# Second convolution layer: identity products on TensorE ahead of the energies

## What was changed

TensorE issues products of the bf16 identity with itself, 512 columns each, ahead of its wait for the gated values of a pair: six for pair 0, four for each of the others. They go into the bank that the energies of that pair then overwrite. Ahead of the staggered part TensorE also waits once for the bf16 identity, which VectorE makes at the start of the program.

```diff
+            def fill(bank, n):
+
+                for _ in range(n):
+                    pe.matmul(bank, identb[:], identb[:, None].to_broadcast([P, 4, P]), start=True, stop=True)
+
             def energies1(p):
+                fill(bank(p, 1), (6, 4, 4, 4)[p])
                 pe.wait_ge(m["vd"], p + 1)
                 for b in range(2):
                     for c in range(2):
...
             in_step((projections, energies, transposes, fused, projections1(0), projections1(1), keys1))
+            pe.wait_ge(s_id, 1)
             staggered(((energies1, 0), (transposes1, 2), (attended1, 3), (tokens, 4)))
```

## The program it belongs to

```python
def _L1_conv_ref(x, Wq, bq, Wk, bk, Wv, bv, Ws, bs, We, be):
    Q = jnp.einsum('oc,bcn->bon', Wq, xf) + bq[:, None]        # 64 rows
    K = jnp.einsum('oc,bcn->bon', Wk, xf) + bk[:, None]
    gate = jax.nn.sigmoid(jnp.mean(Q * K, axis=1, keepdims=True))
    V_dw = (jnp.einsum('oc,bcn->bon', Wv, xf) + bv[:, None]) * gate
    Qs = jnp.einsum('oc,bcn->bon', Ws, xf) + bs[:, None]       # 16 rows
    Ke = jnp.einsum('oc,bcn->bon', We, xf) + be[:, None]       # 16 rows
    energy = jnp.einsum('bcn,bdn->bcd', V_dw, Qs)
    attention = jax.nn.softmax(energy, axis=-1)
    Vout = jnp.einsum('bcd,bdn->bcn', attention, Ke)
    return x + Vout.reshape(b, c, h, w)
```

## Baseline

| what | value |
|---|---|
| time, median of 3 | 599.46 us |
| profiled execution: its own time / its span | 600.38 us / 598.6 us |
| TensorE busy, share of the span | 481.3 us, 80% |
| VectorE busy, share of the span | 411.4 us, 69% |
| mean granted TensorE clock | 0.79 |
| last keys' product (L364) ends | 51.11 us |
| TensorE idle before the first energies (L370), longest | 1.86 us |
| TensorE idle before the second energies | 0.65 us |
| first energies (L370, one pair, 8 records), from 52.96 us | 1.16 us |
| keys' bias (L216) starts / lasts | 69.15 us / 1.98 us |
| last moments of VectorE (L208) start / last | 71.69 us / 0.38 us |
| first instructions of the next stage | 72.36 us |
| VectorE waits for TensorE between 50 and 70 us: L521, L508 | 2.3 us, 1.5 us |

### Its profile

One profiled execution on the slowest core, in us unless ns is written; L12 is line 12 of the kernel. 1 busy time (PEld: TensorE's weight loads), 2 busy tenths in 40 slices (PEclk: granted clock), 3 DMA queues, 4 the chain that ended last, 5 costly groups with the idle time before them and its releaser, 6 DMA issues. The chain is left out here.

```text
span 598.6 us, 9974 instructions
## 1 busy us (share of the span) xinstructions
PE 481.3 (80%) x3062; PEld 386.4 (65%) x3062; DVE 411.4 (69%) x1117; ACT 259.5 (43%) x538; POOL 288.5 (48%) x273
## 2 busy tenths in 40 slices
PE   8898884879667999999436999998956897876742
PEld 4685573859643899989435888887746455654431
DVE  4828659998877458544268588889887875555534
ACT  4623233300310764445144688888832034333314
POOL 3093638879434777776312111111121177777750
PEclk9997877998758999999755555556555799889985
DMA  6000060000460121212320000000005012112226
GB/s 235 2 0 2 20 262 0 1 1 1 158 194 18 50 54 49 54 50 54 86 77 1 1 2 0 1 0 0 2 0 142 0 45 53 54 50 54 52 59 193
DMA packets 26507, 31.06 MB, mean 52 GB/s; under 512 B 3105, under 2 KB 21538, under 8 KB 26338
## 3 DMA queue, kind: packets, MB, share of 16 engines
q1 hardware_dynamic: 21474, 20.29, 10.4%
q0 software_dynamic: 4992, 10.23, 6.5%
HBM read 20.16 MB, written 10.36 MB: 51 GB/s over the span
## 5 line engine op out<-in xcount | busy, mean ns | idle before, releaser
L1112 POOL DMA_INDIRECT xg<-rows_in,idx x78 | 76.4, 979 | 36.4 <-issue 20.1
L1118 POOL DMA_INDIRECT rows_out<-yo,idy x78 | 76.8, 984 | 29.4 <-issue 17.1
L1170 ACT ACTIVATE hraw<-ps 128x512 f32<-128x512 f32 (+1 forms) x78 | 38.3, 491 | 79.4 <-PE ps L1278 79.4
L1481 DVE TENSOR_TENSOR hidden<-ps,hidden 128x512 fp32r<-128x512 f32 (+1 forms) x78 | 43.3, 555 | 42.3 <-ACT hidden L1177 42.3
L1299 PE MATMUL ps<-wHL,hidden 128*128 x234 | 69.7, 349 | 0.6 <-DVE hidden L1481 0.4
L1302 PE MATMUL ps<-wHL,hidden 128*128 x234 | 54.4, 232 | 0.0
L1489 DVE TENSOR_REDUCE yo<-ps 128x128 f32<-128x256 f32 x78 | 32.6, 419 | 24.6 <-DMA rows_out<-yo,idy 13.5
L1163 ACT ACTIVATE xa<-ps 128x128 fp32r<-128x128 f32 x78 | 21.9, 281 | 61.6 <-PE ps L1264 61.6
L1299 PEld LDWEIGHTS ps<-wHL,hidden 128*128 128x128 f32 x234 | 44.7, 191 | 3.6 <-issue 1.5
L1302 PEld LDWEIGHTS ps<-wHL,hidden 128*128 128x128 f32 x234 | 45.2, 193 | 0.0
L1605 POOL CAST vp<-v3f 128x256 bf16<-128x256 f32 x8 | 3.6, 451 | 84.9 <-ACT s L1636 84.9
(11 more groups left out here) (292 smaller groups left out, 1328.5 us busy)
## 6 DMA issues: line engine op xcount, KB each, us to landing
wraw<-in_ex SPq DMA_DIRECT2D x2, 2048.0 KB, 10.0
rows_in<-both SPq DMA_DIRECT2D x8, 512.0 KB, 6.2
both<-rows_out SPq DMA_DIRECT2D x16, 256.0 KB, 4.3
wraw<-in_ex SPq DMA_DIRECT2D x1, 3072.0 KB, 10.9
w<-in_pack SPq DMA_DIRECT2D x1, 1582.0 KB, 8.5
xg<-rows_in,idx POOLq DMA_INDIRECT x78, 2.6
rows_out<-yo,idy POOLq DMA_INDIRECT x78, 2.3
xs<-in_x SPq DMA_DIRECT2D x4, 256.0 KB, 4.9
```

The costliest lines, as they stand in the source:

```text
L1112: pool.indirect_dma_start(xg[:, j % NXG, :], None, xs_d[:], bass.IndirectOffsetOnAxis(idx[:, j:j + 1], 0)).then_inc(ld[j % NXG], 16)
L1118: pool.indirect_dma_start(ys_d[:], bass.IndirectOffsetOnAxis(idy[:, j:j + 1], 0), yo[:, j % NYO, :], None).then_inc(st[j % NYO], 16)
L1170: act.activation(hraw[:, j % 2, :], ps[:, HB + j % 2, 0:hid], ACT.Gelu if layer == 0 else ACT.Silu).then_inc(z["act"], 1)
L1481: dve.tensor_tensor(hL[:, j % 2, :], ps[:, HTB + j % 2, 0:hid], hH[:, j % 2, :].bitcast(F32), ALU.subtract).then_inc(z["hL"], 1)
```

## Forecast, written ahead of the run

TensorE's clock was taken to limit the second layer, then GpSimd's chain and the keys' bias to set its end near 71.0 us; 1.1 us won against 72.07 us shifts later stages, giving 598.3 us, 8 in 10 between 596.6 and 600.4.

## Measured

Run time stayed within half a per cent, down by 0.41%.

With the change the kernel takes 597.53 us (median of 20 runs, 595.11 to 601.56), beside 600.60 us of the kernel before on the same chips (20 runs, 598.35 to 601.52). The ratio is 0.9959, 95% interval 0.9946 to 0.9973: about 2.5 us faster by the ratio, while the two medians alone lie 3.1 us apart. The profiled execution took 596.46 us, its span 594.6 us.

The account below looks back on a forecast made before the run.

Parts of the forecast that it names:

- the sum: Second layer's end: set by the last keys' bias near 71.0 us against VectorE's last moments at 72.07 us, 1.1 us won.
- within 0.3%: Whole kernel: time within 0.3% of the kernel before, chance 0.68, beside 0.22 for faster and 0.10 for slower.
- The clock stays up: Second layer's gate: with the fills, TensorE's granted clock was expected to stay at 1.00 instead of falling to 0.50.
- The way to the other side: Second layer: clock falls anyway, twelve fills lengthen the half-clock stretch about 4.5 us, for 604 us; slower by over 0.3%: 0.10.
- The last eight have no wait to fill and are pure load: Second layer's gate: the last eight of 18 identity products find no TensorE wait to fill and only add load.
- Energies at 1.15 us a pair: Second layer at full clock: energies cost about 1.15 us instead of 1.8, roughly paying for their fills; last end near 60.4 us.
- GpSimd's chain for the keys' bias: End of second layer: last keys' bias waits for this chain, starting at 61.95 us, gains only 0.1 to 0.2 us.
- The later stages shift by it: After the second layer: later stages move earlier by the 1.1 us won there.

## Review

### Why the prediction came out as it did

The time was forecast at 598.3 us in a range of 596.6 to 600.4 and came out at 597.53 us; the direction was right and the size too small: 1.1 us was the sum, about 2.5 us (0.41%, interval 0.27 to 0.54%) was measured, while "within 0.3%" had been given the best chance. A second series with the change (10 runs) gave a ratio of 0.9974 (0.9956 to 0.9992), 1.6 us. That the time itself came within 0.8 us is in part luck: the forecast counted from 599.46 us, the median of three runs of the kernel before, and that of twenty was 600.60 us.

The main cause is TensorE's clock. Before, it fell to half (from 2.4 to 1.2 GHz) at 53.8 us, shortly after TensorE had waited 1.86 us for the first gated values, and came back at 64.0 us; in the three traces of the change it stays at full speed from 51 to 66 us. It is hardly chance: in all seven traces of kernels without the eighteen fills (the products of the identity), or with only part of them, it fell between 53.8 and 55.5 us, six times for 10.2 us and once for 13.6 us; in all four traces with the eighteen it did not. From the first energies to the last token transposes the layer takes 15.6 and 15.9 us in two traces of the kernel before and 13.4 us in all three of the change. That the clock does it, and not the fills' mere presence, is shown by the fills taken in parts: with the six ahead of the first energies alone the clock fell at 55.4 us and the ratio was 0.9990 (0.9978 to 1.0002); with the twelve later ones alone it fell at 54.1 us and the kernel was slower, 1.0078 (1.0055 to 1.0100).

- **The clock stays up: right.** This was the step that decided the direction. Of the reading behind it, full clock came back at 64.0 us and not at 63.3 (a window from 62.5 to 64.5 us is at 0.62: 1.52 us at half and 0.48 us at full), and what is called an image there is a pair. The way to the other side was also real: with the clock fallen, twelve fills lengthened the layer by 3.7 us (forecast 4.5) and the kernel took 605.1 us (forecast 604).
- **"The last eight have no wait to fill and are pure load": wrong for four of them, mostly right for the last four.** They fill no wait that the trace of before showed, because at half clock the energies themselves covered it. At full clock TensorE is free 0.9 us after a pair's energies start, and VectorE starts the gated values of pairs 0 to 2 at 52.01, 53.81 and 55.71 us, 1.8 to 1.9 us apart. So a wait opens between the energies, and the four fills of pair 2 sit in it (55.47 us to the energies at 56.46 us). The last four take 0.86 us in a wait of 0.2 us and hold the last energies up by some 0.6 us: VectorE has the values ready at 57.82 us, TensorE starts at 58.45 us. Whether the clock needs these eight is not shown: with all twelve later fills left out it fell at 55.4 us, after waits of just 0.44 and 0.74 us, and that is ahead of their place. What that run shows is that the four of pair 1 are needed.
- **Energies at 1.15 us a pair: a term of the sum mis-sized.** That was the span of the first eight records, with the drain of the last in it; from start to start they take 0.91 us. With four fills it is 1.8 to 2.0 us, not the 2.05 us of the sum, so the last energies ended at 59.4 us and not at 60.4 us. GpSimd's chain for the keys' bias, which does set the end of the layer as forecast (TensorE waits 1.23 us for it), started 1.08 us earlier instead of 0.1 to 0.2. The keys' bias ended at 70.0 us instead of the forecast 71.0, and the next stage began at 70.3 us, 2.07 us ahead of the kernel before instead of 1.1; about 0.2 us of that lead was there before the layer.
- **"The later stages shift by it": wrong, and the larger miss.** At the next stage's projections the clock fell as well before, at 77.7 us for 6.8 us in one trace and at 78.2 us for 3.4 us in the other. It did not fall there in any of the three traces of the change, though the change adds nothing to that stage. From the first product of that stage to its last group of projections TensorE takes 15.2 and 13.7 us before, 12.3 us after. That this is worth time by itself is shown by a kernel without the change, whose TensorE did two more f32 products of 512 columns in that stage's wait of 2.2 us and kept full clock in its trace: ratio 0.9941 (0.9925 to 0.9957).

Why the projections keep full clock is not settled. Both kernels idle 2.18 us for the first normalised rows and 0.74 us more ahead of the projections. The clock fell there in all six traces of kernels that lacked part or all of the change and left those waits unfilled, and in none of the three with it, so it goes with the change and is hardly chance. It is not the shorter idle time just ahead of the stage (0.30 instead of 1.27 us): filling that alone gave 1.0006 (0.9993 to 1.0019) and the clock fell in both traces. Nor is it that the same waits come 2 us earlier, or that no fall came shortly before: in the second trace of the change the clock was at half from 69.3 to 72.7 us and the waits ended at 76.88 and 78.71 us, as in the second trace of the kernel before (76.85 and 78.68 us), where the clock then fell, while in the change it stayed at 1.00. What is left was not tried. The Trainium skill ("TensorE: Matmul & The Clock Gate", section "What's actually happening") says that the activity monitor's window is free-running and does not start anew with the kernel. The traces agree that a fall is not bound to one point of the program: in two executions of the kernel before the projections' fall lasted 6.8 and 3.4 us, and in one of three executions of the change the clock fell under the keys' bias, for 3.4 us, and cost 1.5 us.

The two leads together are 5.0 us at 91.7 us in the first pair of traces, and the kernel won 2.5 us. Little of it is taken back later: from the next keys' bias, which TensorE starts after those projections (at 91.55 to 100.36 us), to the end of the span takes 501.9 to 503.6 us in all eleven traces. Two things are known of the difference. The first trace of the kernel before had the longer fall in the projections: against the second trace the lead is 3.8 us at the same place (95.50 to 91.71 us). And only that first trace had 6.7 us of full clock from 402 us on, where the other ten are at half; it is the one with 501.9 us. First the kernel before in its first trace, then in its second:

```profile
400.00:412.00 12.00, 10.41 (x107) 8.79 (x104) 11.15 (x36) 10.22 (x16) 1.12 (x3) 0.78 0.00 0
```

```profile
400.00:412.00 12.00, 12.00 (x99) 10.28 (x96) 10.35 (x33) 9.75 (x15) 0.65 (x2) 0.50 0.00 0
```

ScalarE's copies of the transposed weights in the later attention show what it is worth: they run from 338.8 to 442.4 us in the first trace, from 338.0 to 442.4 us in the second and from 334.3 to 438.7 us in the kernel after, so the first trace gains 0.8 us there. And the timed runs of the change spread from 595.1 to 601.6 us; two of the three traced executions lie near the fast end (596.46 and 596.14 us). What the clock does in those above 600 us is in no trace, so the last microsecond stays open. Open as well is how much of the second layer's 2 us reaches the end on its own: the next stage's wait filled, without and with the change, gave 0.9941 and 0.9956 with overlapping intervals, while in one trace of each the second is 2.15 us ahead at the next keys' bias and 1.3 us at the end.

### What to carry to other kernels

Where a chain of short waits has TensorE at half clock, price the chain anew at full clock before calling a filler product load: waits hidden under slow products open up again, and a filler in them costs less than it seems. A filler in the longest wait alone may not hold the clock: here the shorter second wait had to be filled too. Then look for the next place after the edit where the granted clock falls, since its fall may be gone with the change; here that was worth about as much as the edited layer (1.4 to 2.9 us beside 2 us), and filling that one wait alone did as well. A filler that fails to hold the clock is paid at half clock (3.7 us here), so it should be tried whole and in parts.

### What the runs showed of the hardware

- TensorE busy by the profile is no warrant of full clock. In the kernel before it was busy for 11.3 of the 12 us from 54 to 66 us, at a granted clock of 0.58. With the six fills alone the clock fell at 55.4 us though TensorE had idled only 0.44 and 0.74 us since the fills; what ran between were energies of 16 columns with a new weight load for each.
- A product of the bf16 identity with 512 columns takes 0.215 us from start to start at full clock (four from 57.59 to 58.45 us) and 0.43 us at half (four from 60.71 to 62.42 us in the kernel with only the twelve fills of pairs 1 to 3). The Trainium skill ("TensorE: Matmul & The Clock Gate", section "Wait — 56ns, not 53.3ns?") gives 215.7 ns and 426.7 ns for 512 columns; the traces agree within 1%.
- Executions of one kernel differ in how long a fall of the clock lasts and in whether one happens, enough to move a point of the timeline by 1.5 us between two traces (3.48 instead of 1.98 us for the same keys' bias). A lead read from one pair of traces needs a second pair.
